# Copying the high and low parts of q and k inside on-chip memory, into four lanes a feature

## The diff under test

The order of the rows in the contraction becomes feature by feature, with four lanes for each (16 x 4 = 64 rows): for q the lanes hold high, high, low, for k low, high, high, and the fourth holds zeros on q's side and ones on k's; the last row of the 64 holds the negated maxima on q's side. The lanes are copied straight from `qk_hi` and `qk_lo` to `stack` by DMA within on-chip memory, six copies of 256 KB a half, where before four writes and six reads went through DRAM. `qk_hi` and `qk_lo` get two buffers. Only the first pair of heads is computed directly; the second comes from the copy, with the whole first half. The rounding of x to its high part is done by GpSimd instead of ScalarE for sequences 1 to 3. The weights of q and k come in two transfers, one for each half of the heads, and the first row of maxima is stored by four transfers. To make room, `y`, `q_all`, `fexp` and `fa_now` share the memory of other tiles. The diff, cut to its core:

```diff
-ROWS = TERMS * HD
+LANES = 4
+TOP = LANES * HD - 1
...
-FIRST_STEPS = {"k0": 0, "dq1": 1, "dk1": 2, "q1": 3, "k1": 4, "v0": 5, "v1": 6, "cond": 7, "norms": 7, "coh0": 8,
-               "max0": 9, "fpre": 9, "coh1": 10, "z": 11, "zt": 13, "fpair": 16, "flog": 20}
+FIRST_STEPS = {"k0": 0, "q1": 1, "k1": 2, "v0": 3, "v1": 4, "cond": 5, "norms": 5, "coh0": 6,
+               "coh1": 8, "max0": 9, "fpre": 9, "z": 10, "zt": 12, "fpair": 14, "flog": 18}
...
+def max_rows_landed(gg):
+
+    return 16 * (gg + 4)
+
+
+def pair_at(gg, pair):
+
+    slot, _ = slot_of(gg // 2)
+    return 0 if gg == 0 and pair == 0 else 1 + 4 * slot + 2 * (gg % 2) + pair
...
-        qk_hi = sb("qk_hi", [P, 2, S], F32R)
-        qk_lo = sb("qk_lo", [P, 2, S], F32R)
+        qk_hi = sb("qk_hi", [P, 2, 2, S], F32R)
+        qk_lo = sb("qk_lo", [P, 2, 2, S], F32R)
         dir_part = sb("dir_part", [P, 2, S], F32R)
-        stack = sb("stack", [P, 2, HALF_SLOTS * 4, S], F32R)
+        stack = sb("stack", [P, 2, 1 + HALF_SLOTS * 4, S], F32R)
...
-        scratch = nc.dram_tensor("qk_scratch", (2 * B, 4, P, S), F32, kind="Internal").ap()
...
-            sp.dma_start(w_dir[:, :, 0:256], dir_w[:, :, 0:256]).then_inc(ld_dir, 16)
+            sp.dma_start(w_dir[:, :, :], wdirT.rearrange("(k p) n -> p k n", p=P)).then_inc(ld_dir, 16)
+            sp.dma_start(w_raw[:, :, 0:E], qkv_w[:, :, 0:E]).then_inc(ld_qk0, 16)
             sp.dma_start(col[:, :], cols).then_inc(ld_col, 16)
-            sp.dma_start(w_raw[:, :, 0:2 * E], qkv_w[:, :, 0:2 * E]).then_inc(ld_qk, 16)
             sp.wait_ge(ld_dir, 16)
-            sp.dma_start(w_dir[:, :, 256:512], dir_w[:, :, 256:512]).then_inc(ld_dir, 16)
+            sp.dma_start(w_raw[:, :, E:2 * E], qkv_w[:, :, E:2 * E]).then_inc(ld_qk1, 16)
...
-            def write_qk(half):
-                dst = scratch[half].rearrange("n p s -> p n s")
+            def copy_stack(half):
+                slot, turn = slot_of(half)
+                if half < HALF_SLOTS:
+                    sp.wait_ge(ones_done, 1 if half < 2 else 2)
+                    sp.wait_ge(zeros_done, 1 if half < 2 else 2)
+
+                wait(sp, t_filled, 16 * (half - HALF_SLOTS + 1))
                 for side in range(2):
-                    wait(sp, q_hi_done, 2 * half + side + 1)
-                    sp.dma_start(dst[:, 1 + side], qk_hi[:, side].bitcast(F32)).then_inc(side_written[side], 16)
-                    wait(sp, q_lo_done, 2 * half + side + 1)
-                    sp.dma_start(dst[:, 3 * side], qk_lo[:, side].bitcast(F32)).then_inc(side_written[side], 16)
-
-            def read_stack(half):
-                slot, turn = slot_of(half)
-                for side in range(2):
-                    sp.wait_ge(side_written[side], 32 * (half + 1))
-
-                wait(sp, max_loaded, 16 * max(2 * half - 2, half))
-
-                wait(sp, t_filled, 16 * (half - HALF_SLOTS + 1))
-                first = 2 if half == 0 else 0
-                if half < HALF_SLOTS:
-                    sp.wait_ge(ones_done, 1)
-                src = scratch[half].rearrange("n (r a h) s -> a r n h s", r=HD, a=2)
-                for a in range(2):
-                    for t, (q_part, k_part) in enumerate(((1, 3), (1, 2), (0, 2))):
-                        dst = stack[64 * a + t * HD:64 * a + (t + 1) * HD, :, 4 * slot + first:4 * slot + 4, :]
-                        sp.dma_start(dst.bitcast(F32), src[a][:, q_part:k_part + 1:k_part - q_part, first:4, :]
-                                     ).then_inc(stack_loaded[slot], 16)
+                    low_lane = 2 if side == 0 else 0
+                    sp.wait_ge(q_hi_done, 2 * half + side + 1)
+                    for lane in range(TERMS):
+                        if lane != low_lane:
+                            copy_lane(half, slot, side, lane, qk_hi)
+                    sp.wait_ge(q_lo_done, 2 * half + side + 1)
+                    copy_lane(half, slot, side, low_lane, qk_lo)
+
+            def copy_lane(half, slot, side, lane, part):
+                dst = stack[lane:P:LANES, side, 1 + 4 * slot:5 + 4 * slot, :]
+                sp.dma_start(dst.bitcast(F32), part[:, half % 2, side, :].bitcast(F32)
+                             ).then_inc(stack_loaded[slot], 16)
...
+            copy_stack(0)
+            copy_stack(1)
             load_x(1)
-            write_qk(0)
-            read_stack(0)
-            write_qk(1)
-            read_stack(1)
             for b in range(B):
                 if b + 1 < B:
-                    write_qk(2 * b + 2)
-                    read_stack(2 * b + 2)
+                    copy_stack(2 * b + 2)
...
-            def x_low(b):
+            def x_split(b):
+                pool.wait_ge(ld_x, 16 * (b + 1))
+                if b >= 2:
+                    wait_job(pool, ("v1", b - 2))
+                nc.gpsimd.tensor_copy(x_hi[:, b % 2], x_raw[:, :, :]).then_inc(x_hi_done, 1)
...
+            nc.gpsimd.memset(stack[:, 0, 1:9, :].bitcast(F32), 0.0).then_inc(zeros_done, 1)
+            split_weights(0, 0, E, ld_qk0)
+            split_weights(1, E, 2 * E, ld_qk1)
+            split_weights(2, 2 * E, 3 * E, ld_wv)
+            split_weights(3, 3 * E, 4 * E, ld_wc)
             nc.gpsimd.memset(vals[:, :, :, :], 0.0).then_inc(v_blank, 1)
             pool.wait_ge(v_blank, 1)
             nc.gpsimd.memset(vals[:, :, :, HD:HD + 1], 1.0).then_inc(v_blank, 1)
             pool.wait_ge(v_blank, 2)
-            split_weights(0, 0, 2 * E, ld_qk)
-            split_weights(1, 2 * E, 3 * E, ld_wv)
-            split_weights(2, 3 * E, 4 * E, ld_wc)
+            nc.gpsimd.memset(stack[:, 0, 9:13, :].bitcast(F32), 0.0).then_inc(zeros_done, 1)
...
-            x_low(1)
             for g in range(G):
                 values(0, g)
             sum_values(0)
+            x_split(1)
...
-                wait(act, side_written[side], 32 * (2 * b + half))
-                m = COL_BQK + 2 * side + half
-                nc.scalar.activation(qk_hi[:, side, :], bank(job), ACT.Identity,
+                if 2 * b + half >= 2:
+                    slot, turn = slot_of(2 * b + half - 2)
+                    act.wait_ge(stack_loaded[slot], 96 * (turn + 1))
+                m = COL_BQK + 2 * half + side
+                nc.scalar.activation(qk_hi[:, half, side, :], bank(job), ACT.Identity,
                                      bias=col[:, m:m + 1]).then_inc(q_hi_done, 1)
...
+                gg = G * b + g
+                first, last = pair_at(gg, 0), pair_at(gg, 1)
+                dst = stack[TOP:P:64, 0, first:last + 1:last - first, :].bitcast(F32)
+                src = max_rows[:, :].bitcast(F32)
+                if gg:
+                    act.dma_start(dst.rearrange("a h (i p) -> a (h i) p", p=P), src).then_inc(max_loaded, 16)
+                    return
+                for a in range(2):
+                    for h in range(2):
+                        r = IT * (2 * a + h)
+                        act.dma_start(dst[a:a + 1, h], src[r:r + IT]).then_inc(max_loaded, 16)
...
-            nc.vector.memset(stack[:, 1, 2:, :].bitcast(F32), 1.0).then_inc(ones_done, 1)
+            nc.vector.memset(stack[:, 1, 1:9, :].bitcast(F32), 1.0).then_inc(ones_done, 1)
...
                 if n == 0:
                     qk_low(("q0", 0))
+                if n == 3:
+                    nc.vector.memset(stack[:, 1, 9:13, :].bitcast(F32), 1.0).then_inc(ones_done, 1)
...
-                p = 4 * slot + 2 * (gg % 2) + pair
-                if gg == 0:
-                    if i == 0:
-                        pe.wait_ge(dir_lo_done, 2 * (pair + 1))
-                elif u % 16 == 0 or u == 8:
+                p = pair_at(gg, pair)
+                if u == 0:
+                    pe.wait_ge(dir_lo_done, 2)
+                elif u % 16 == 0 or u == 4:
                     pe.wait_ge(stack_loaded[slot], 96 * (turn + 1))
                 slot_free(("S", u))
                 for a in range(2):
                     ins = nc.tensor.matmul(pair_ps[SLOT["S", u]][:, a, :],
-                                           stack[64 * a:64 * a + ROWS, 0, p, i * P:(i + 1) * P],
-                                           stack[64 * a:64 * a + ROWS, 1, p, :], start=True, stop=True)
+                                           stack[64 * a:64 * a + TOP, 0, p, i * P:(i + 1) * P],
+                                           stack[64 * a:64 * a + TOP, 1, p, :], start=True, stop=True)
...
+    def by_lane(a, spare):
+        first = a[:2 * E].reshape(2, H // 2, 2, HD, -1)[:, 0]
+        out = np.zeros((2, 2, HD, LANES, first.shape[-1]), np.float32)
+        for t in range(TERMS):
+            out[:, :, :, t] = first
+        out[1, :, HD - 1, LANES - 1] = spare
+        return out.reshape(2 * P, -1)
+
+
+    low = np.zeros((2, 2, HD, LANES), np.float32)
+    low[0, :, :, 2] = low[1, :, :, 0] = 1.0
...
```

(107 more changed lines are left out.)

## The computation

```python
B, S, E, H, HD = 4, 512, 256, 16, 16
qkv = (x @ Wqkv.T + bqkv).reshape(Bb, Ss, 3, H, HD).transpose(2, 0, 3, 1, 4)
q, k, v = qkv[0], qkv[1], qkv[2]
attn = softmax(einsum('bhid,bhjd->bhij', q, k) / sqrt(HD))
...
mod = (1.0 - fi) * mod + fi * fa[:, None, :, None]      # fi = 0.21
out = einsum('bhij,bhjd->bhid', mod, v)
x = x + (out @ Wout.T + bout)
...
x = x + x_rotated      # the quaternion map of x
```

## Where the time went without the edit

| | before |
|---|---|
| time, median of 2 runs | 309.67 us (307.47 to 311.88) |
| profiled execution, its own time | 307.31 us |
| its span | 305.5 us |
| TensorE busy | 276.4 us (90%) |
| VectorE busy | 197.7 us (65%) |
| ScalarE busy | 176.0 us (58%) |
| GpSimd busy | 157.8 us (52%) |
| shares of the chain that ended last | TensorE 60%, VectorE 16%, DMA 14% |
| TensorE idle before the score products, released by the stack's reads | 7.2 us in 2 waits |
| moved by DMA | 31.11 MB |

### Its profile

One profiled execution on the slowest core, in us unless ns is written; L12 is line 12 of the kernel. 1 busy time (PEld: TensorE's weight loads), 2 busy tenths in 40 slices (PEclk: granted clock), 3 DMA queues, 4 the chain that ended last, 5 costly groups with the idle time before them and its releaser, 6 DMA issues.

```text
span 305.5 us, 4278 instructions
## 1 busy us (share of the span) xinstructions
PE 276.4 (90%) x1579; PEld 131.4 (43%) x1579; DVE 197.7 (65%) x227; ACT 176.0 (58%) x214; POOL 157.8 (52%) x143
## 2 busy tenths in 40 slices
PE   8998497698989999999899999999999978899973
PEld 6446244143434454444444454446444423344322
DVE  6486264546765767878587668886677778865113
ACT  3325034447655867676467767675567676656760
POOL 3933649996399889993002059970000299900000
PEclk9999697969968999999999999999999999999999
DMA  7727749669650953199516933596049600102002
GB/s 238 211 46 221 182 70 117 159 89 120 138 212 1 142 68 137 72 121 136 193 69 89 119 72 137 85 121 179 34 87 121 105 2 1 35 1 71 1 0 71
DMA packets 16020, 31.11 MB, mean 102 GB/s; under 512 B 2232, under 2 KB 8248, under 8 KB 14656
## 3 DMA queue, kind: packets, MB, share of 16 engines
q1 hardware_dynamic: 15168, 30.15, 49.7%
q10 hardware_dynamic: 832, 0.69, 0.8%
HBM read 20.21 MB, written 10.49 MB: 100 GB/s over the span
## 4 chain that ended last, share of the span: by engine, by line
PE 60%; DVE 16%; DMA 14%; issue 4%; SPq 2%; POOL 1%; ACT 1%; DVEq 0%; ACTq 0%; POOLq 0%
PE o_ps L1018 16%; DVE maxima L660 12%; PE job_ps L794 12%; PE pair_ps L990 11%; PE pair_ps L1003 10%; DMA stack<-qk_scratch 6%; DMA stack<-max_rows 5%; PE job_ps L908 4%; DVE qk_lo L676 2%; DMA w_raw<-wqkvT 2%; DMA qk_scratch<-qk_lo 2%; SPq L313 1%; PE pair_ps L882 1%; PE job_ps L866 1%; PE job_ps L849 1%
## 5 line engine op out<-in xcount | busy, mean ns | idle before, releaser
L660 DVE TENSOR_REDUCE maxima<-pair_ps 128x2 f32<-128x1024 f32 x128 | 155.4, 1221 | 72.5 <-PE pair_ps L990 72.4
L513 ACT ACTIVATE probs<-pair_ps 128x1024 f32<-128x1024 f32 x128 | 130.6, 1024 | 67.6 <-PE pair_ps L1003 66.9
L990 PE MATMUL pair_ps<-stack 48*128 48x512 f32 x256 | 65.5, 508 | 7.7 <-DMA stack<-qk_scratch 7.2
L1018 PE MATMUL o_ps<-probs,vals 128*32 128x512 f32 x512 | 70.3, 622 | 0.8 <-ACT probs L513 0.8
L1003 PE MATMUL pair_ps<-stack 49*128 49x512 f32 x256 | 57.8, 450 | 9.3 <-DVE maxima L660 6.6
L990 PEld LDWEIGHTS pair_ps<-stack 48*128 48x128 f32 x256 | 24.7, 190 | 58.0 <-issue 40.4
L389 POOL TENSOR_TENSOR vals<-v_new,row 128x256 f32<-128x256 f32 x16 | 11.3, 730 | 50.2 <-ACT v_new L545 49.6
L1003 PEld LDWEIGHTS pair_ps<-stack 49*128 49x128 f32 x256 | 25.0, 191 | 28.0 <-DVE maxima L660 18.6
L488 POOL TENSOR_TENSOR prod<-amap,x_tok 128x1024 f32<-128x1024 f32 x12 | 28.5, 2377 | 0.9
L372 POOL TENSOR_TENSOR x_lo<-x_raw,x_hi 128x1024 fp32r<-128x1024 f32 x3 | 7.1, 2375 | 35.4 <-ACT x_hi L519 35.4
L490 POOL TENSOR_TENSOR y<-y,prod 128x1024 f32<-128x1024 f32 x8 | 19.0, 2379 | 0.6
(11 more groups left out here) (134 smaller groups left out, 297.5 us busy)
## 6 DMA issues: line engine op xcount, KB each, us to landing
stack<-qk_scratch SPq DMA_DIRECT2D x42, 256.0 KB, 8.8
qk_scratch<-qk_hi SPq DMA_DIRECT2D x16, 256.0 KB, 5.4
qk_scratch<-qk_lo SPq DMA_DIRECT2D x16, 256.0 KB, 5.8
x_tok<-x SPq DMA_DIRECT2D x4, 512.0 KB, 13.8
out<-y SPq DMA_DIRECT2D x8, 256.0 KB, 2.2
x_raw<-xT SPq DMA_DIRECT2D x3, 512.0 KB, 5.6
fa_now<-fa_rows SPq DMA_DIRECT2D x4, 256.0 KB, 7.8
stack<-qk_scratch SPq DMA_DIRECT2D x6, 128.0 KB, 4.6
```

Of the source, the lines that this page charges most:

```text
L513: nc.scalar.activation(probs[:, t % 4, :, :], ps[:, :, :], ACT.Exp, scale=SCALE).then_inc(exp_done, 1)
L660: nc.vector.tensor_reduce(maxima[:, gg % 2, :, pair, i], pair_ps[SLOT["S", u]][:, :, :], AX_X, ALU.max, negate=True).then_inc(s_reduced, 1)
L990: ins = nc.tensor.matmul(pair_ps[SLOT["S", u]][:, a, :], stack[64 * a:64 * a + ROWS, 0, p, i * P:(i + 1) * P], stack[64 * a:64 * a + ROWS, ...
L1018: ins = nc.tensor.matmul(o_ps[h * VW:(h + 1) * VW, :], vals[:, j, gg % G * HG + h, :], probs[:, (2 * k + h // 2) % 4, h % 2, :], start=(j ...
```

## A guess before measuring

TensorE was taken to bound the loop from 100 us on, the stack to set the pace in the first 60 us; 9 us of schedule plus returning clock, 12 us in all off 307.3 to 309.7, gave 297 us (290 to 304).

## On the chip

Run time went down by 4.2%.

| | before | after |
|---|---|---|
| time, median | 307.64 us (302.36 to 311.88, 10 runs) | 292.39 us (289.73 to 293.61, 11 runs) |
| ratio to before | | 0.958 (95% interval 0.952 to 0.964) |
| profiled execution, its own time | 307.31 us | 289.89 us |
| its span | 305.5 us | 287.9 us |

A forecast was written before the change was run, and what follows sets the result against it.

The forecast's parts named there:

- A copy of 5 to 10 us lands at about 25 us, and the fifth step waits some 4 us: Start-up: k's low part, ready at 17.5 us, is copied in 5 to 10 us; the fifth step waits near 21 us.
- Step sixteen at 48 us, that is 9 us: Second half copied by 35 us, so step sixteen needs no wait: about 48 us instead of 57.2, 9 us won.
- Part of 3.2 us of clock comes back: TensorE over 60 to 70 us: with the second clock dip gone, part of 3.2 us returns, 12 us in all.
- The two direct products, 1.98 us each, leave TensorE: First steps: the second direct pair's two products, 1.98 us each, leave TensorE, helping step eight run near 32 us.
- Four small transfers in place of one, about 1 us: Storing the first maxima takes four small transfers instead of one, a cost of about 1 us against the gain.
- GpSimd's added roundings fall in its slack: The roundings added to GpSimd were counted against the gain but expected to fall in its slack; no size given.
- The other side: Copies take 13 us, the fifth step waits to 31 us and GpSimd delays the second batch: 308 us; slower given 0.04.

## Looking back

### Why the prediction was right, and which terms were mis-sized

The main cause: the parts of q and k no longer go through DRAM on their way to the stack. TensorE had waited 4.95 us for the first reads and 2.27 us for the second, with the clock at half behind each wait. With that hop alone put back, the kernel after went from 292.39 to 305.2 us, 12.8 of the 15.3 us that the change had won in the medians (by the ratios three quarters: 0.989 against 0.958). In that kernel the fifth step waited 6.23 us, for it has one directly computed pair of heads; the kernel before had two. The forecast was 297 us (290 to 304) and named this cause; 292.39 us lies near its fast end. Point by point:

- **"A copy of 5 to 10 us lands at about 25 us, and the fifth step waits some 4 us."** Wrong, and the largest error. The price was taken between two reads from DRAM (5.71 and 13.06 us), which is another path, another layout and a crowded queue. The copies landed 2.4 us after their issue (median); the fifth step ran at 20.95 us with no wait, the ninth at 26.9 us instead of the forecast 32 us.
- **"Step sixteen at 48 us, that is 9 us."** It ran at 44.0 us: 13.2 us. The 4 us of wait that never came are the difference; without them its own sum would have ended near 293 us.
- **"Part of 3.2 us of clock comes back."** About right in size, only partly in place. From step 16 to step 32 the lead grew from 13.2 to 16.5 us. But over steps 16 to 24, where the kernel before ran at 0.68, it grew by 1.4 us; 1.9 us came between steps 28 and 32, where its clock was at half again from 87 to 93 us, a spell that the forecast did not have. With the waits of the kernel before filled by unread products, its fastest executions took 301.3 us at a mean clock of 0.993, against 289.8 us of the kernel after at 0.991. So about 11.5 us are schedule, and about 4 us of the median difference are clock.
- **"The two direct products, 1.98 us each, leave TensorE."** They did, and in the medians it won nothing: with a second direct pair put back the kernel took 290.68 us. At nearly the same mean clock, two executions stood 1.5 us apart. The products fell where TensorE has idle time anyway before step 20. The forecast counted a shorter busy time as if nothing behind it had slack.
- **"Four small transfers in place of one, about 1 us."** Too small by itself: their issue took 3.08 us on ScalarE's queue, where one had taken 1.13 us, and the exponential behind them released TensorE after 1.28 us of idle time. What that costs in the end was not tried.
- **"GpSimd's added roundings fall in its slack."** True: no wait of TensorE names GpSimd after its first. But the forecast missed that ScalarE has no such slack at that place. With the rounding back on ScalarE the kernel took 295.74 us; with nine unread products in the idle stretch of 2.21 us it took 291.48 us. So most of those 3.4 us came through the clock; at like clocks some 1.5 us are left.
- **The other side, 308 us by a fifth step that waits until 31 us.** The wait came only with the hop put back, to 26.9 us, and gave 305.2 us. The danger was real, but it belonged to the path through DRAM.

That an idle stretch is paid for twice was shown alone: a wait of 3.63 us, put before the ninth step with all work left as it was, cost 6.75 us, with a granted clock of 0.83, 0.74 and 0.92 in the three stretches of 10 us from 30 us on (5.3 us by the ratios to the kernel before). The Trainium skill (TensorE: Matmul & The Clock Gate, section "Loop structure matters more than you think") warns that waiting for a DMA between bursts of matmuls sends the array back to half clock; the trace agrees. The clock fell from 1.00 to 0.50 in the 4.95 us wait of the kernel before, and also behind an idle stretch of 2.21 us.

Still open: a quarter of the gain (hop put back, 1.1% faster than before) belongs to the other parts together, and the parts do not simply add up: the hop (12.8 us) and the place of the rounding (3.4 us) are together more than the 15.3 us of the whole, for each run also changes what the clock does. The layout is one candidate, for it also changed the transfers (below); it was not tried alone. Nor was it tried whether unread products would steady the kernel after, whose runs spread from 289.7 us at a mean clock of 0.991 to 293.6 us at 0.975.

### What to carry to other kernels

A rearrangement of partitions that is needed soon belongs in one on-chip DMA, not in a write to DRAM and a read behind it; price it from a transfer of the same path and layout, or bound it from below too, and let the destination spread over all partitions (a likely gain here, not tried alone). When a start-up phase waits, look at the granted clock in the stretches behind the wait: a few us of idle time can cost as much again, and if the wait can't be removed, cheap products into a free bank may be worth more than they take. Work that is removed from the bottleneck engine pays little where that engine has idle time before the next point at which it must wait: here 4.0 us of products were worth between nothing and 1.5 us.

### What the runs showed of the hardware that was not expected

- **With the new layout the transfers were faster, not only fewer.** The kernel before and the one with the hop put back both send 15,168 packets over the main queue, 30.15 and 30.68 MB. In the first the packets took 49.7% of the 16 engines' span, in the second 29.8%; the reads of 256 KB landed after 8.8 us and 3.8 us (medians). The writes to DRAM, whose own order did not change, also landed sooner (5.4 and 5.8 us before, 2.5 and 2.0 us), so part of it may be a queue that was less crowded. Both read rows of 2 KB from DRAM. But before, each transfer wrote 16 neighbouring partitions, and in the new order every fourth of all 128. The Trainium skill (SBUF — State Buffer, section "Door 1: The DMA port swizzle") says that DMA bandwidth goes by how many of 16 ports the partitions reach; by its table 16 neighbours from partition 0 reach four ports and every fourth partition reaches all, as an estimate. The shares above agree with it, though no run changed the layout alone.
- **Added work made a kernel faster.** Nine products, 2.36 us of TensorE's time, took 4.3 us off the median, for the idle stretch that they filled had been followed by some 13 us at half clock.
- **The length of one idle stretch does not settle what the clock does.** Before the thirteenth step, an idle stretch of 1.28 us left the clock at 1.00 in the kernel after; one of 2.21 us, with the rounding on ScalarE, was followed by 0.57 over the next 16 us, and the end came 3.4 us later in the medians. But in the kernel with the added wait, idle stretches of 1.25 us at that step and 0.88 us behind it, no longer than in the kernel after, were followed by 0.50 from 41 to 45 us. And in the kernel before the clock fell at 87 us with no idle stretch over 0.84 us in the 10 us ahead of it. What decides was not found.
